# Softmax sums on TensorE, normalisations through a centring matrix, and a later second pair in the state-space front

### What does this kernel compute?

```python
def layernorm(x, g, b):                      # eight times, over 64 channels
    m = x.mean(-1, keepdims=True)
    v = ((x - m) ** 2).mean(-1, keepdims=True)
    return (x - m) * rsqrt(v + 1e-5) * g + b

def window_attention(x, p):                  # 49 tokens a window, 8 heads of 8
    q, k, v = split(x @ p['qkv_w'].T + p['qkv_b'])
    attn = softmax(q * SCALE @ k.T + bias)   # over 49 keys
    return (attn @ v) @ p['proj_w'].T + p['proj_b']

def mamba(x):                                # over 3,168 positions, 128 x 16 states
    xi, z = split(x @ in_proj_w.T + in_proj_b)
    xi = silu(conv4(xi) + conv_b)
    dt, B, C = split(xi @ x_proj_w.T); dt = softplus(dt @ dt_proj_w.T + dt_proj_b)
    y = scan(exp(dt * A), dt * B * xi) . C + xi * D
    return (y * silu(z)) @ out_proj_w.T + out_proj_b
```

### What does the change do?

Three parts. (1) In attention the probabilities are no longer normalised before the transposes; TensorE sums the transposed exponentials by a 0/1 matrix into the second half of the output's PSUM bank, ScalarE makes the reciprocals by Ln and Exp, and VectorE multiplies the attention output by them, half a row at a time. (2) `layer_norm` becomes `crossed_norm`: one matmul by I - 1/64 gives the centred values, each half written into the other half of the partitions; squares are divided between ScalarE and GpSimd, the affine step goes to GpSimd (in the one pass that adds to a residual it stays on VectorE and all squares on ScalarE), the loops are unrolled, and the neighbours write their halves crossed to suit. (3) In the state-space front the work of the second pair of rows, and of its first row, comes eight units later, and the places of the normalisation's steps move.

```diff
@@ crossed_norm (was layer_norm; shown: the new engine programs)
+    def by_scalar(c):
+        return plus is not None or c % 3 == 0
...
+                for c in range(NCH + LAG):          # TensorE
...
+                    for half in range(2):
+                        if c < NCH:
+                            m = pe.matmul(xc[halves[1 - half], c % UX, :CH], core.centre[halves[half], :],
+                                          src[halves[half], c * CH:(c + 1) * CH], start=True, stop=True)
...
+                        if v >= 0:
+                            m = pe.matmul(var[halves[half], v % UV, :CH], core.ones64[halves[half], halves[half]],
+                                          sq[halves[half], v % U, :], start=True, stop=True)
...
+                        dve.tensor_tensor(sc[:, v % U, :] if affine else cols(dst, v), xc[:, v % UX, :CH],
+                                          rs[:, v % U, :], ALU.mult).then_inc(scaled, 1)
+                    if c < NCH and not by_scalar(c):
...
+                        dve.tensor_copy(xs[:, (pool_squares[c] - 1) % U, :], xc[:, c % UX, :CH]).then_inc(copied, 1)
...
+                    if c < NCH and by_scalar(c):
...
+                        act.activation(sq[:, c % U, :], xc[:, c % UX, :CH], ACT.Square).then_inc(scalar_squared, 1)
...
+                    if c < NCH and not by_scalar(c):
...
+                        pool.tensor_tensor(sq[:, c % U, :], xs_c, xs_c, ALU.mult).then_inc(pool_squared, 1)
+                    v = c - 5
+                    if affine and v >= 0:
+                        if plus is not None:
+                            pool.wait_ge(normed, CREDIT + BN + v + 1)
+                            pool.tensor_tensor(cols(plus, v), cols(plus, v), out[:, v % U, :], ALU.add).then_inc(added, 1)
+                        else:
+                            pool.wait_ge(scaled, CREDIT + B + v + 1)
+                            pool.tensor_scalar(cols(dst, v), sc[:, v % U, :], gamma, beta, ALU.mult,
+                                               ALU.add).then_inc(normed, 1)
@@ attention
-                    pool.tensor_tensor(pr, pr, rc[:, buf % 2, :].unsqueeze(2).to_broadcast([P, 2 * NH, WN]),
-                                       ALU.mult).then_inc(probs, 1)
...
-                    pe.wait_ge(probs, CREDIT + BQ + g + 1)
+                    pe.wait_ge(exped, CREDIT + BQ + g + 1)
...
+                    first = q % 2 * 2 * WN
+                    for hp in range(4):
+                        for half in range(2):
+                            at = 0 if half else 16
+                            probs, turn = hp * P + 64 * half, 4 * P + (-64 if half else 64)
+                            m = pe.matmul(op[32 * hp:32 * hp + 32, HALF + first:HALF + first + 2 * WN],
+                                          core.sum_heads[0:2 * WN, at:at + 32],
+                                          pt[:, probs:probs + 2 * turn].rearrange("p (w n) -> p w n", w=2)[:, :, 0:WN],
+                                          start=(half == 0), stop=(half == 1))
...
-                    act.activation(oc[:, :], op[:, :ROW], ACT.Copy).then_inc(o_out, 1)
+                def reciprocals(c, h):
...
+                    act.activation(ls[:, h, :], op[:, HALF:2 * HALF], ACT.Ln).then_inc(summed, 1)
+                    act.wait_ge(summed, CREDIT + n + 1)
+                    act.activation(rc[:, h, :], ls[:, h, :], ACT.Exp, scale=-1.0).then_inc(inverted, 1)
...
-                    dve.tensor_reduce(sm[:, q % 2, :], e[:, q].rearrange("p w (h m) -> p (w h) m", m=WN),
-                                      AX.X, ALU.add).then_inc(summed, 1)
-                    dve.wait_ge(summed, CREDIT + BQ + g + 1)
-                    dve.wait_ge(probs, CREDIT + BQ + g + 1 - 2)
-                    dve.reciprocal(rc[:, q % 2, :], sm[:, q % 2, :]).then_inc(inverted, 1)
+                def divide(c, h):
...
+                    dve.tensor_tensor(oc[:, h * HALF:(h + 1) * HALF], op[:, 0:HALF], rc[:, h, :],
+                                      ALU.mult).then_inc(o_out, 1)
@@ state-space stage
+    PAIR_AT = [NU * (2 * pr - 3) + 8 + (8 if pr == 1 else 0) for pr in range(NP)]
+    ROW_AT = [NU * (j - 3) + (8 if j == 2 else 0) for j in range(NK)]
...
-                    if w == 8 and k % 2 and 0 <= (k + 3) // 2 < NK // 2:
-                        convolve((k + 3) // 2)
+                    if t in PAIR_AT:
+                        convolve(PAIR_AT.index(t))
...
-                    if w == 14 and 0 <= k + 3 < NK:
-                        project(k + 3)
+                    if t - 14 in ROW_AT:
+                        project(ROW_AT.index(t - 14))
```

More of the change, by code:

```diff
@@ L30 @@
 ROW = NW * WN
+HALF = ROW // 2
 NH = 8
@@ L91, in ps, with crossed_norm @@
         return ctx.enter_context(self.nc.psum_tensor(name, shape, dt))
-def layer_norm(core, src, dst, gamma=None, beta=None, plus=None):
+def crossed_norm(core, src, dst, gamma=None, beta=None, plus=None):
     nc = core.nc
     U = 4
-    k = core.count_pass("ln")
+    UX, UV, LAG = 6, 2, 3
+    k = core.count_pass("crossed")
     B = k * NCH
-    added_before = core.passes.get("ln_added", 0) * NCH
+    BN = core.passes.get("cn_normed", 0) * NCH
+    BA = core.passes.get("cn_added", 0) * NCH
+    affine = gamma is not None
+    def by_scalar(c):
+        return plus is not None or c % 3 == 0
+    scalar_before, pool_before = core.squares
+    scalar_squares = [scalar_before + sum(by_scalar(i) for i in range(c + 1)) for c in range(NCH)]
+    pool_squares = [pool_before + sum(not by_scalar(i) for i in range(c + 1)) for c in range(NCH)]
+    core.squares = scalar_squares[-1], pool_squares[-1]
+    if affine:
+        core.count_pass("cn_normed")
@@ L106, in layer_norm @@
     if plus is not None:
-        core.count_pass("ln_added")
+        core.count_pass("cn_added")
     s = core.sem
-    mean_mm, centred, squared, var_mm = s("ln_mean"), s("ln_centred"), s("ln_squared"), s("ln_var")
-    logged, rstd, scaled, normed, added = s("ln_logged"), s("ln_rstd"), s("ln_scaled"), s("ln_normed"), s("ln_added")
-    affine = gamma is not None
+    centre_mm, copied, scalar_squared, pool_squared, var_mm, logged, rstd, scaled, normed, added = (
+        s("cn_centre"), s("cn_copied"), s("cn_scalar_squared"), s("cn_pool_squared"), s("cn_var"), s("cn_logged"), s("cn_rstd"), s("cn_scaled"), s("cn_normed"),
+        s("cn_added"))
@@ L112, in layer_norm @@
+    halves = (slice(0, C), slice(C, 2 * C))
     with ExitStack() as ctx:
[L113 to L120, removed]
@@ L122, in cols @@
-        def cols(t, c):
[L123 to L136, removed]
+        xs = core.sb(ctx, f"cn{k}_xs", [P, U, CH])
+        sq = core.sb(ctx, f"cn{k}_sq", [P, U, CH])
@@ L138, in layer_norm @@
+        lg = core.sb(ctx, f"cn{k}_lg", [P, U, CH])
+        rs = core.sb(ctx, f"cn{k}_rs", [P, U, CH])
+        sc = core.sb(ctx, f"cn{k}_sc", [P, U, CH]) if affine else None
+        out = core.sb(ctx, f"cn{k}_out", [P, U, CH]) if plus is not None else None
+        xc = core.ps(ctx, f"cn{k}_xc", [P, UX, 512])
+        var = core.ps(ctx, f"cn{k}_var", [P, UV, 512])
+        def cols(t, c):
+            return t[:, c * CH:(c + 1) * CH]
         with nc.Block() as block:
@@ L140, in _ @@
             def _(pe):
[L141 to L151, removed]
@@ L152, in _ @@
-                steps(pe, step)
+                for c in range(NCH + LAG):
+                    v = c - LAG
+                    if c < NCH:
+                        pe.wait_ge(scaled, CREDIT + B + c + 1 - UX)
+                    if v >= 0:
+                        if by_scalar(v):
+                            pe.wait_ge(scalar_squared, CREDIT + scalar_squares[v])
+                        else:
+                            pe.wait_ge(pool_squared, CREDIT + pool_squares[v])
+                        pe.wait_ge(logged, CREDIT + B + v + 1 - UV)
+                    for half in range(2):
+                        if c < NCH:
+                            m = pe.matmul(xc[halves[1 - half], c % UX, :CH], core.centre[halves[half], :],
+                                          src[halves[half], c * CH:(c + 1) * CH], start=True, stop=True)
+                            if half:
+                                m.then_inc(centre_mm, 1)
+                        if v >= 0:
+                            m = pe.matmul(var[halves[half], v % UV, :CH], core.ones64[halves[half], halves[half]],
+                                          sq[halves[half], v % U, :], start=True, stop=True)
+                            if half:
+                                m.then_inc(var_mm, 1)
@@ L154, in _ @@
             @block.vector
             def _(dve):
[L156 to L164, removed]
+                for c in range(NCH + 6):
+                    v = c - 5
+                    if 0 <= v < NCH:
@@ L165, in step @@
                         dve.wait_ge(rstd, CREDIT + B + v + 1)
                         if affine:
[L167 to L171, removed]
```

(140 more changed lines are left out.)

57 lines of the change are left out of this document (26 added, 31 removed).

### Where does the old version spend its time?

The page is one execution under the profiler, slowest core; times in us unless marked ns, Lnnn a source line. Parts: engine busy times, 40 slices in busy tenths (PEclk is TensorE's granted clock), DMA queues, the critical chain, the costliest instruction groups (busy, mean ns, idle before and its releaser), DMA issues. The chain is left out here.

```text
span 2231.9 us, 37825 instructions
## 1 busy us (share of the span) xinstructions
PE 1781.8 (80%) x11516; PEld 709.5 (32%) x11516; DVE 1534.2 (69%) x2288; ACT 1415.1 (63%) x2715; POOL 1190.7 (53%) x1190
## 2 busy tenths in 40 slices
PE   8677777797777777987776777677766697899997
PEld 4244444422444444332221222122211223333333
DVE  4588887634887886427999999999999617311112
ACT  5556666666566665757776767666765576555553
POOL 0177777301677774016999999999998203000000
PEclk9899999898898998997766766676675799999997
DMA  2000000000000000006564656565654000000002
GB/s 68 3 2 6 4 6 1 1 0 3 2 6 4 4 4 1 1 1 147 119 147 112 144 114 140 113 142 114 140 118 103 19 0 0 1 1 1 1 1 58
DMA packets 58404, 103.35 MB, mean 46 GB/s; under 512 B 18496, under 2 KB 36992, under 8 KB 58112
## 3 DMA queue, kind: packets, MB, share of 16 engines
q1 hardware_dynamic: 58240, 101.26, 20.0%
HBM read 84.21 MB, written 17.03 MB: 45 GB/s over the span
## 5 line engine op out<-in xcount | busy, mean ns | idle before, releaser
L1375 POOL TENSOR_TENSOR mb_hc<-mb_hst,mb_crep 128x396 f32<-128x396 f32 x512 | 515.5, 1026 | 42.8 <-DVE mb_hst L1331 38.0
L1331 DVE TENSOR_TENSOR_SCAN mb_hst<-mb_da,mb_carry,mb_dr 128x396 f32<-128x396 f32 x448 | 456.1, 1018 | 0.0
L1194 ACT ACTIVATE mb_da<-mb_rep,a_t 128x396 f32<-128x396 f32 x512 | 305.7, 619 | 154.6 <-DVE mb_hst L1331 152.4
L438 POOL TENSOR_TENSOR at_e<-at_e,at_rc 128x784 f32<-128x784 f32 x128 | 192.2, 1502 | 184.1 <-DVE at_rc L825 182.9
L1317 DVE TENSOR_TENSOR mb_dr<-mb_rep,mb_brep 128x396 f32<-128x396 f32 x512 | 278.4, 544 | 6.9 <-issue 6.9
L1144 PE MATMUL mb_ysum<-mb_hc,pack_mamba 128*32 128x396 f32 x1024 | 162.0, 717 | 111.9 <-POOL mb_hc L1375 111.5
L543 PE MATMUL at_tp<-pack_base,at_e 128*98 128x128 f32 x1024 | 167.8, 289 | 99.4 <-ACT at_pt L694 87.2
L1547 ACT ACTIVATE me_hid<-me_ps,pack_moe 128x396 f32<-128x396 f32 x256 | 137.1, 586 | 132.1 <-PE me_ps L1505 132.1
L694 ACT ACTIVATE at_pt<-at_tp 98x512 f32<-98x512 f32 x256 | 151.9, 593 | 96.0 <-PE at_tp L543 95.3
L447 POOL TENSOR_TENSOR at_km<-at_kf,pack_base 128x784 f32<-128x784 f32 x128 | 193.3, 1512 | 3.8 <-ACT at_kf L657 3.8
L1132 PE MATMUL mb_brep<-mb_bc,pack_mamba 32*128 32x396 f32 x256 | 159.0, 711 | 27.4 <-DVE mb_dr L1317 26.6
(11 more groups left out here) (194 smaller groups left out, 3148.6 us busy)
## 6 DMA issues: line engine op xcount, KB each, us to landing
mb_rep<-dt_rows SPq DMA_DIRECT2D x128, 396.0 KB, 6.4
mb_crep<-c_rows SPq DMA_DIRECT2D x128, 198.0 KB, 8.3
dt_rows<-mb_dtu SPq DMA_DIRECT2D x32, 396.0 KB, 2.4
out_dram<-st_tok SPq DMA_DIRECT2D x32, 99.0 KB
tx_w<-txt_w_dram SPq DMA_DIRECT2D x12, 129.0 KB, 2.0
pack_swin<-swin_dram SPq DMA_DIRECT2D x2, 649.5 KB, 7.2
pack_mamba<-mamba_dram SPq DMA_DIRECT2D x1, 1040.5 KB, 9.9
pack_moe<-moe_dram SPq DMA_DIRECT2D x1, 977.0 KB, 4.7
```

Of the source, the lines that this page charges most:

```text
L438: pool.tensor_tensor(pr, pr, rc[:, buf % 2, :].unsqueeze(2).to_broadcast([P, 2 * NH, WN]), ALU.mult).then_inc(probs, 1)
L1194: act.activation(da[:, g % DAB, :], rep[:, k % 2, w % 4, 0, :], ACT.Exp, scale=p["A"][:, w:w + 1]).then_inc(decay, 1)
L1331: dve.tensor_tensor_scan(hst[:, g % HSB, :], da[:, g % DAB, :], dr[g % DRB][:, :CH], before, ALU.mult, ALU.add).then_inc(scanned, 1)
L1375: pool.tensor_tensor(hc[:, g % HCB, :], hst[:, g % HSB, :], crep[:, k % 2, w // 4, :], ALU.mult).then_inc(hc_done, 1)
```

### What were the times without the change?

| what | value |
|---|---|
| median of 3 runs | 2229.37 us (2225.12 to 2232.34) |
| the profiled execution's own time | 2233.67 us |
| its span | 2231.9 us, granted TensorE clock 0.846 |
| PE busy | 1781.8 us (80%) |
| DVE (VectorE) busy | 1534.2 us (69%) |
| ACT (ScalarE) busy | 1415.1 us (63%) |
| POOL (GpSimd) busy | 1190.7 us (53%) |

### What did the forecast say?

Limits after the change: TensorE in attention, GpSimd in six normalisation passes; the state-space front loses part of a VectorE stall. 2229 - 62 + 36 - 8 - 6 = 2189 us, between 2132 and 2238; faster 0.79.

### What happened to the run time?

The edit saved 2.9% of the run time.

The median fell from 2227.24 us (2225.11 to 2232.34, 4 runs) to 2163.43 us (2160.11 to 2164.77, 4 runs): a ratio of 0.9708, with a 95% interval of 0.9689 to 0.9727. The profiled execution took 2164.44 us, with a span of 2162.6 us (2231.9 before) and a granted clock of 0.861.

A forecast was written before the change was run, and what follows sets the result against it.

The forecast's parts named there:

- its two large terms: Attention, -62 us (0.48 us off each of 128 quarters), and six of the eight normalisation passes, +6 us each, +36 us.
- The forecast's own other way: Normalisations: if GpSimd's affine step were as quick as its product, passes would gain, time near 2135 us; no separate chance given.
- the price of GpSimd's affine step: Normalisations: sixteen steps at 1.53 us and ten squares at 1.03 make GpSimd the limit, 36 us a pass with ramp.
- the other two: Normalisations: the two passes that do not hand gamma and beta to GpSimd give back about 4 us each, -8 us.
- the relief that the forecast mentioned and did not count: Normalisations: TensorE and ScalarE get relief in a pass of 30 us for 16 chunks; no size of its own.
- VectorE's chain: Attention before the change: bias, maximum, centring, sum and reciprocal on VectorE, busy 241 of 308 us, hold up the rest.
- TensorE would become the limit: Attention: 3.7 us of TensorE work a quarter plus 0.6 us of sum matmuls sets 4.3 to 4.4 us, from 4.85.
- the stall of 6.9 us near the start: State-space front: VectorE idles 6.9 us in the scan's first 53 us; later second-pair work takes back 6 us.
- the sign of a term: Normalisations: the six passes that hand gamma and beta to GpSimd become slower, +6 us a pass, +36 us.

### Why was the prediction right in sum and wrong in its two large terms?

The forecast was 2189 us, from 2132 to 2238, and faster; the kernel took 2163.43 us, 0.971 of the time before. The direction and the range held, but by luck as much as by reasoning, as two errors of opposite sign met: the normalisations were called 28 us slower and became 34.1 us faster, and attention was called 62 us faster and gained 32.1 us. The forecast's own other way, an affine step on GpSimd as quick as its product and a time near 2135 us, came true in its condition (672 ns against 1,026); the time stayed above it, as attention gained only half of what was forecast.

**The main cause of the gain** has two halves of nearly equal size: quadrant matmuls (four of 64 x 64 in place of two of 128 x 128) in the normalisations, where whole matmuls again cost 30.7 of the 34.1 us, and the softmax sums taken off VectorE in attention, where the old sums put back beside the new cost 22.5 of the 32.1 us. The state-space stage added 5.0 us.

**Normalisations: the step that failed is the price of GpSimd's affine step.** The forecast took 1.53 us for it, scaled from a tensor-scalar with a minimum and an addition (1,496 ns on 384 columns), and 1.03 us for a square; it concluded that GpSimd would need 35 us a pass (16 chunks of 396 columns) and set the pace. Measured were 672 ns and 846 ns, so ten squares and sixteen affine steps are 10 x 0.846 + 16 x 0.672 = 19.2 us, well inside a pass of 26.5 us. The six passes that hand the step over became 23.7 us faster, where 36 us slower was forecast; the other two became 10.4 us faster, where 8 was. The Trainium skill's page "GPSIMD Engine Reference", section "Elementwise — side-by-side cycle accounting", gives 1.03 cycles an element for a body of at most two operations and about 2.6 for two inputs; at its 1.2 GHz an estimate for 396 columns is 0.34 us and 0.86 us besides the dispatch. The trace agrees in the order of the two, with 672 and 846 ns, and not in their distance.

With GpSimd out of the way, the relief that the forecast mentioned and did not count came through. Before, TensorE was busy for 27.09 of 30 us in the window around the first pass, the opening's last matmuls among them; in 24 us of the second pass it waited 3.6 us at the start and 0.2 us after that. When the centring and the variance were done by whole 128 x 128 matmuls again, all else as in the new kernel, it took 2192.89 us: 30.7 of the 34.1 us were gone. When the affine step alone went back to VectorE, it took 2169.32 us, and the passes lost 8.1 us. So it was TensorE that held a pass, and the four 64 x 64 matmuls that run at once took it off the limit. The Trainium skill's page "TensorEngine Tiling (Array Packing)", section "The Solution", says that the array can work as four independent 64 x 64 tiles; the trace agrees, with starts within 0.02 us and 0.90 us for the four where two whole ones need 1.49 us.

**Attention: the reading of what limits before was right in the main, the new limit was not.** The forecast said that VectorE's chain held the kernel before back. With the old sum and reciprocal put back on VectorE beside the new way, unused, the kernel took 2188.88 us and attention lost 22.5 of its 32.1 us, which bears this out for 70% of the gain; the cause of the other 10 us stays open. The step that failed is that TensorE would become the limit at 4.3 to 4.4 us a quarter (two windows): a quarter takes 4.59 us, and TensorE is busy for 86.3 of 100 us, not for all of them. It still waits 13.3 us of 100 for ScalarE. The forecast left out that the division waits: VectorE stands 24.1 us of 100 in front of it, in program order ahead of the next centring, so that the exponential, and the copy of transposes behind it, come late. It waits for ScalarE's turn: in 60 of 64 cases the sums had been done for 1.1 to 2.4 us when ScalarE, in its program order, came to the reciprocals. With the reciprocals made by VectorE itself the kernel took 2146.14 us, attention lost another 21.9 us, and TensorE's wait for the copies fell from 9.1 to 5.0 us in 100, although each reciprocal costs VectorE 1.38 us. It is the place of the wait and not ScalarE's time: with two other ScalarE copies made twice, which kept ScalarE busy 0.28 us longer a quarter (the reciprocals' leaving freed 0.26 us), the kernel took 2169.71 us and attention only 3.4 us more.

TensorE's work was no idle rival: with the sums issued twice, 43 us more of TensorE in all, attention took 30.2 us longer. So a quarter is now mostly TensorE's work plus its waits for ScalarE, and either lengthens it. As the sums lie ready, the reciprocals could stand earlier in ScalarE's program; whether that order would take the wait away without the 1.38 us was not tried.

**State-space front: right in size, by an incomplete mechanism.** The forecast expected 6 us from the stall of 6.9 us near the start, and 5.0 came. In fact the front gained 10.7 us up to unit 12: 5.2 before the first scan, and the rest when the stall of 6.9 us went and one of 1.4 us stayed. Which part of the change brought the first 5.2 us is not shown: the second pair's work, which was emitted ahead of the first scan, now comes behind it, and the normalisation's steps are placed anew. Then 5.4 us were given back at unit 35: the first row of the second pair, now eight units later, arrived late, ScalarE waited 7.2 us for its transfer, and the next pair's activations and row behind it held VectorE for 5.3 us. This is read from the two traces; no run moved the places alone, and the stage varies by about 3 us (771.9 to 774.8 us over the seven kernels with the new front, 778.8 before).

### What carries over to other kernels?

Price an operation by its own kind: a row of the same engine with other arithmetic was off by a factor of 2.3 here, and it turned the sign of a term. When work is moved off the limiting engine, look at what is left of it in that engine's program order: a short operation that waits for another engine can hold up the long ones behind it. Here moving the two reciprocals out of that order gave 21.9 us more, two thirds of what attention had gained. A matmul that is block-diagonal or block-antidiagonal in halves was better issued as quadrants here, where TensorE set the pace: 0.90 us a chunk in place of 1.49.

### What was not expected of the hardware?

Two quadrant matmuls from different halves of the rows write to the two halves of one PSUM bank in the new normalisation, with starts 0.02 us apart and no delay to be seen. The Trainium skill's page "TensorEngine Tiling (Array Packing)" says under "Gotcha 1: PSUM Pressure" that different row tiles cannot access the same bank simultaneously; for different partitions of a bank this trace does not bear that out.

VectorE's records in the scan grew although nothing ran slower. One group of the profile after, and VectorE's timeline around one unit, before and then after:

```profile
L1347 DVE TENSOR_TENSOR_SCAN mb_hst<-mb_da,mb_carry,mb_dr 128x396 f32<-128x396 f32 x448 | 515.2, 1151 | 0.0
```

```profile
1200.22 1.02 DVE L1331 TENSOR_TENSOR_SCAN mb_hst<-mb_da,mb_carry,mb_dr 128x396 f32<-128x396 f32 x1
1201.17 0.54 DVE L1317 TENSOR_TENSOR mb_dr<-mb_rep,mb_brep 128x396 f32<-128x396 f32 x1
1201.63 1.02 DVE L1331 TENSOR_TENSOR_SCAN mb_hst<-mb_da,mb_carry,mb_dr 128x396 f32<-128x396 f32 x1
```

```profile
1200.59 1.09 DVE L1347 TENSOR_TENSOR_SCAN mb_hst<-mb_da,mb_carry,mb_dr 128x396 f32<-128x396 f32 x1
1201.53 0.61 DVE L1333 TENSOR_TENSOR mb_dr<-mb_rep,mb_brep 128x396 f32<-128x396 f32 x1
1201.99 1.09 DVE L1347 TENSOR_TENSOR_SCAN mb_hst<-mb_da,mb_carry,mb_dr 128x396 f32<-128x396 f32 x1
```

The mean of a scan reads 1,151 ns after and 1,018 before, but from one scan to the next it is 1.40 to 1.41 us in both: records of neighbours overlap, and the distance of starts is the cost.
